# A three-layer gated graph network: the first state's sum moved to VectorE, and the borders between pairs rearranged

**Profiler page.** How to read it: one execution, slowest core, us unless ns; L and a number is a source line. 1 busy time by engine, 2 the same in 40 slices (tenths; PEclk the granted TensorE clock), 3 DMA queues, 4 the chain that set the end, 5 groups by cost and what they waited for, 6 DMA issues and landing times.

```text
span 1766.5 us, 37303 instructions
## 1 busy us (share of the span) xinstructions
PE 1691.8 (96%) x13739; PEld 1343.5 (76%) x13739; DVE 1549.4 (88%) x2801; ACT 1279.8 (72%) x2502; POOL 1034.7 (59%) x820
## 2 busy tenths in 40 slices
PE   7899999999999999999999999999999999999997
PEld 5677878777777787777778787777777878787776
DVE  6999889898988989889898898989889898898877
ACT  5777776867777677777777768677777777767665
POOL 4557466475655647566475655647556475664643
PEclk9999999999999999999999999999999999999998
DMA  4334333433343434343343333333434343333231
GB/s 149 84 73 108 72 85 92 95 92 94 60 109 83 102 81 88 89 90 90 92 100 86 71 96 96 96 84 66 114 74 106 78 91 90 84 92 76 43 85 49
DMA packets 337870, 154.80 MB, mean 88 GB/s; under 512 B 270672, under 2 KB 321104, under 8 KB 337744
## 3 DMA queue, kind: packets, MB, share of 16 engines
q1 hardware_dynamic: 337744, 152.88, 36.5%
HBM read 69.47 MB, written 16.78 MB: 49 GB/s over the span
## 4 chain that ended last, share of the span: by engine, by line
PE 65%; DVE 11%; POOL 10%; ACT 5%; issue 5%; DMA 3%; SPq 0%; DVEq 0%; ACTq 0%; POOLq 0%
PE agg_ps L1344 8%; PE agg_ps L1346 8%; PE b_ps L1297 5%; PE b_ps L1299 5%; PE b_ps L1300 5%; PE p_ps L1297 3%; PE p_ps L1300 3%; PE p_ps L1299 3%; PE a_ps L1300 3%; PE a_ps L1297 3%; PE a_ps L1299 3%; DVE r_sb L977 3%; POOL nat_lo L518 3%; POOL prod_sb L470 3%; PE bn_ps L1299 2%
## 5 line engine op out<-in xcount | busy, mean ns | idle before, releaser
L482 POOL TENSOR_TENSOR ta_lo<-ta_sb,ta_hi 128x256 f16<-128x256 f32 x384 | 307.1, 802 | 239.9 <-ACT ta_hi L613 237.8
L1344 PE MATMUL agg_ps<-mask,nat_hi 128*128 128x512 f16 x768 | 291.2, 379 | 5.6 <-DMA nat_lo<-hT_lo 5.6
L1346 PE MATMUL agg_ps<-mask,nat_lo 128*128 128x512 f16 x768 | 291.1, 379 | 0.0
L488 POOL TENSOR_TENSOR th_lo<-th_sb,th_hi 128x512 f16<-128x512 f32 x96 | 115.8, 1206 | 256.6 <-ACT th_hi L618 256.6
L476 POOL TENSOR_TENSOR hT_lo<-hT,hT_hi 128x1024 f16<-128x1024 f32 x95 | 206.4, 2173 | 92.4 <-ACT hT_hi L608 92.4
L1297 PE MATMUL b_ps<-th_hi,wh_hi 128*128 128x256 f16 x576 | 157.5, 273 | 32.2 <-DVE p_ps L1009 30.8
L637 ACT ACTIVATE n_sb<-n_sb,bih_sb,gate_unscale 128x512 f32<-128x512 f32 (+1 forms) x193 | 156.0, 809 | 40.5 <-DVE n_sb L962 40.4
L922 DVE SCALAR_TENSOR_TENSOR ta_sb<-agg_ps,c_sb 128x256 f32<-128x256 f32 x192 | 80.6, 420 | 113.1 <-ACT agg_hi L646 113.1
L613 ACT ACTIVATE ta_hi<-ta_sb 128x256 f16<-128x256 f32 x384 | 160.0, 417 | 0.9
L608 ACT ACTIVATE hT_hi<-hT 128x1024 f16<-128x1024 f32 x95 | 100.6, 1059 | 82.1 <-DVE hT L987 82.1
L1299 PE MATMUL b_ps<-th_lo,wh_hi 128*128 128x256 f16 x576 | 157.2, 273 | 0.0
(11 more groups left out here) (237 smaller groups left out, 6080.1 us busy)
## 6 DMA issues: line engine op xcount, KB each, us to landing
adj_in<-adj SPq DMA_DIRECT2D x32, 1024.0 KB, 7.8
x_in<-x SPq DMA_DIRECT2D x32, 512.0 KB, 4.1
x_out<-x SPq DMA_DIRECT2D x32, 512.0 KB, 4.9
out<-x_out SPq DMA_DIRECT2D x31, 512.0 KB, 3.2
nat_hi<-hT_hi SPq DMA_TRANSPOSE x64, 3.1
nat_lo<-hT_lo SPq DMA_TRANSPOSE x64, 3.1
stage<-w_t SPq DMA_DIRECT2D x3, 256.0 KB, 5.7
stage<-wih_t SPq DMA_DIRECT2D x2, 384.0 KB, 4.2
```

What stands on the lines that cost most here:

```text
L482: pool.tensor_tensor(ta_lo[:, k, :], ta_sb[:, k, :], ta_hi[:, k, :], ALU.subtract).then_inc(ta_lo_ready[k], 1)
L488: pool.tensor_tensor(th_lo[:, 0:2, :], th_sb[:, 0:2, :], th_hi[:, 0:2, :], ALU.subtract).then_inc(th13_lo_ready, 1)
L1344: pe.matmul(agg_ps[:, j, :], nat_hi[m][:, j, c, :], mask[m][:, c, :], start=c == 0, stop=False)
L1346: mm = pe.matmul(agg_ps[:, j, :], nat_lo[m][:, j, c, :], mask[m][:, c, :], start=False, stop=c == SC - 1)
```

**Old kernel.**

| What | Value |
|---|---|
| median of 3 runs | 1766.97 us (1766.3 to 1768.28) |
| profiled execution, its own time | 1768.27 us |
| its span in the trace | 1766.5 us |
| TensorE matmuls busy | 1691.8 us, 96% |
| VectorE (DVE) busy | 1549.4 us, 88% |
| ScalarE (ACT) busy | 1279.8 us, 72% |
| GpSimd (POOL) busy | 1034.7 us, 59% |

**Task.**

```python
h = jnp.maximum(_layernorm(x, axis=-1), 0.0)
A = (adj != 0).astype(x.dtype)
for i in range(3):
    m = jnp.einsum('bnd,de->bne', h, weight[i])
    aggr = jnp.einsum('bst,bsd->btd', A, m)
    # gated cell
    gi = aggr @ w_ih.T + b_ih
    gh = h @ w_hh.T + b_hh
    i_r, i_z, i_n = jnp.split(gi, 3, axis=-1)
    h_r, h_z, h_n = jnp.split(gh, 3, axis=-1)
    r = jax.nn.sigmoid(i_r + h_r)
    z = jax.nn.sigmoid(i_z + h_z)
    n = jnp.tanh(i_n + r * h_n)
    h = (1.0 - z) * n + z * h
return x + h
```

**Change tried.** The sum of a pair's first states goes from GpSimd to VectorE, between the two operations of `weigh`, at the borders of pairs (the very first pair keeps its sum on GpSimd). At the two items where this happens, VectorE does both shared sums ahead of `renew`. GpSimd splits T1 ahead of `th24`. The statistics of the normalization move to the start of items 1 and 3, and their mean and variance to the middle. In the opening, VectorE's work and ScalarE's last weight parts are reordered.

```diff
@@ gpsimd
-            def sum_h0(p, m, first=False):
-
-                if not first:
-                    pool.wait_ge(h_new, items(p - 1, m))
-                pool.wait_ge(turned[m], turns(p, 0))
-                pool.tensor_tensor(state(m, 0, first)[:, :, :], hT_hi[m][0][:, :, :], hT_lo[m][0][:, :, :],
+            def sum_first(m):
+
+                pool.wait_ge(turned[m], turns(0, 0))
+                pool.tensor_tensor(hT[m][:, :, :], hT_hi[m][0][:, :, :], hT_lo[m][0][:, :, :],
                                    ALU.add).then_inc(h0_summed, 1)
...
             def item(p, q, first, last):
                 l, m = q // 2, q % 2
+                ta_low(p, q, T1)
                 th24_low(p, q)
-                ta_low(p, q, T1)
                 ta_low(p, q, T2)
                 if first and q % 2 == 0:
                     forms_low(l, 2)
-                if q == 0:
-                    sum_h0(p, 1)
-                if q == ITEMS - 1 and not last:
-                    sum_h0(p + 1, 0)
                 ta_low(p, q, T3)
@@ scalar
+                rawh_high_last()
+                raw_high_last(0)
                 copy_m5(0, 0)
@@ vector
+            def sum_h0(p, m):
+
+                dve.wait_ge(turned[m], turns(p, 0))
+                dve.tensor_tensor(h0T[m][:, :, :], hT_hi[m][0][:, :, :], hT_lo[m][0][:, :, :],
+                                  ALU.add).then_inc(h0_summed, 1)
+
-            def weigh(p, q, early):
+            def weigh(p, q, early, last=False):
...
                                          op0=ALU.mult, op1=ALU.subtract).then_inc(dif_ready, 1)
+                if q == ITEMS - 1:
+                    sum_h0(p + 1, 1)
+                if q == ITEMS - 2 and not last:
+                    sum_h0(p + 1, 0)
                 dve.wait_ge(z_sig[0][1], items(p, q))
...
-                ahead = q in (1 if first else 0, 3) and not last
-                offset = q in (2 if first else 1, 4) and not last
+                ahead = q in (1, 3) and not last
+                offset = q in (2, 4) and not last
                 g = q // 2
+                if ahead:
+                    dve.wait_ge(x_loaded[g], loads(p + 1))
+                    ln_statistics(g)
+                    dve.wait_ge(ln_stats, SC * graphs(p + 1, g))
                 dve.wait_ge(ta_lo_ready[T1], items(*ended))
...
-                weigh(*ended, first)
-                renew(*ended, first)
-                shared_sum(p, q)
+                weigh(*ended, first, last)
+                if q in (0, ITEMS - 1):
+                    shared_sum(p, q)
+                    shared_sum_n(p, q)
+                    renew(*ended, first)
+                else:
+                    renew(*ended, first)
+                    shared_sum(p, q)
                 if q < ITEMS - 1 or not last:
                     dve.wait_ge(th13_lo_ready, items(p, q))
                     th13_sum(*coming, early)
-                shared_sum_n(p, q)
+                if q not in (0, ITEMS - 1):
+                    shared_sum_n(p, q)
+                if ahead:
+                    ln_mean_var(g)
+                    dve.wait_ge(ln_aggr, SC * graphs(p + 1, g))
+                    ln_eps(g)
...
@@ the opening, before first_item
             rawh_low_top()
+            ta1_sum(0, 0)
+            low_agg(0, 0, 0)
             raw_low_top(0)
+            th13_sum(0, 0, True)
+            ta2_sum(0, 0)
+            low_agg(0, 0, 1)
+            th2_sum(0, 0, True)
+            th4_sum(0, 0, True)
+            ta4_sum(0, 0)
+            ta3_sum(0, 0)
```

More of the change, by code:

```diff
@@ L527, in first_item @@
             def first_item():
+                ta_low(0, 0, T1)
                 th24_low(0, 0)
-                ta_low(0, 0, T1)
                 ta_low(0, 0, T2)
+                rstd(0, 1)
                 formh_low(2)
@@ L537, in first_item @@
                 ta_low(0, 0, T4)
-                sum_h0(0, 1, True)
+                sum_first(1)
                 th13_low(0, 1)
@@ L560, in item @@
                     ln_lo(p + 1, m)
-                if q in (1 if first else 0, 3) and not last:
+                if q in (1, 3) and not last:
                     rstd(p + 1, q // 2)
@@ L575, in _ @@
             formh_low(0)
-            sum_h0(0, 0, True)
+            sum_first(0)
             form_low(0)
@@ L580, in _ @@
             form_low(1)
-            rstd(0, 1)
             first_item()
@@ L689, in gates_second @@
                                    ACT.Copy).then_inc(form_hi_ready, 1)
+                if weights:
+                    z_gate(c22_sb, 1, 1)
+                    z_gate(a_ps, 0, 0)
                 if not last:
@@ L693, in gates_second @@
                     th13_high(*following(p, q))
-                z_gate(c22_sb, 1, 1)
-                z_gate(a_ps, 0, 0)
+                if not weights:
+                    z_gate(c22_sb, 1, 1)
+                    z_gate(a_ps, 0, 0)
                 act.wait_ge(pre_ready[0][0], items(p, q))
@@ L719, in first_item @@
                 ln_hi(0, 1)
-                rawh_high_last()
-                raw_high_last(0)
                 act.activation(prod_sb[:, 1, :, :], prod_sb[:, 1, :, :], ACT.Copy,
                                scale=wx_scale[:, 0:1]).then_inc(wx_scaled, 1)
+                act.wait_ge(biases_ready, 2)
                 act.wait_ge(rz11_ready, 1)
@@ L838, in _ @@
             form_high(1)
-            act.wait_ge(biases_ready, 2)
             first_item()
@@ L1027, in first_item @@
             def first_item():
[L1028 to L1033, removed]
                 first_statistics(1)
@@ L1040, in first_item @@
                     make_form(0, k)
-                    if k == 2:
-                        ln_offset(0, 1)
+                rawh_low_last()
+                raw_low_last(0)
+                ln_offset(0, 1)
                 shared_sum(0, 0)
@@ L1046, in first_item @@
                 make_mask(1)
-                rawh_low_last()
-                raw_low_last(0)
                 corner_sum(0, 0)
@@ L1098, in item @@
                 if offset:
-                    ln_offset(p + 1, (q - 1) // 3 if not first else (q - 2) // 2)
+                    ln_offset(p + 1, (q - 2) // 2)
                 corner_sum(p, q)
@@ L1117, in item @@
                 pre_n(p, q, 1, 1, c22n_sb)
[L1118 to L1121, removed]
                 dve.wait_ge(n12_ready, items(p, q))
@@ L1124, in item @@
                 pre_n(p, q, 0, 1, pn_ps)
[L1125 to L1128, removed]
                 if l == LAYERS - 1 and not last:
@@ L1261, in _ @@
                               ALU.mult).then_inc(biases_ready, 1)
-            th13_sum(0, 0, True)
-            th2_sum(0, 0, True)
-            th4_sum(0, 0, True)
             dve.wait_ge(biases_ready, 2)
```

**After the run.** New time over old: 1.0065, so slower.

The changed kernel took 1778.88 us (median of 4, 1776.78 to 1781.38) against 1767.62 us before: 11 us slower, ratio 1.0065, 95% interval 1.0048 to 1.0082. The forecast was 1727 us.

The account below looks back on a forecast made before the run. TensorE was taken to bound the kernel, busy for 1691.8 of 1766.5 us, so only its waits could pay: 1766.97 - 30.8 - 9 - 4 = 1723, with some returning as other waits, forecast 1727 us, range 1717 to 1743.

Parts of the forecast that it names:

- 30.8 us (TensorE's waits for the shared sum): At the two items summing a pair's first state, starting the shared sum 2 us earlier removes 32 waits, 30.8 us.
- 9 us (for T1, a summand that GpSimd splits): GpSimd takes T1's `ta_lo` ahead of a longer operation, ending most of 11.4 us in 15 TensorE waits: 9 us off.
- 4 us (the opening): In the opening, half of the 7.8 us of waits for `agg_lo` was to go: 4 us off.
- some 4 us return: Some of the removed waiting was to return as other waits, raising the summed 1723 us to 1727.
- its lateness is harmless: At the two items, the later renewal was to cost nothing, the state being final and not read again by TensorE.
- The sum on VectorE: Behind the update's first operation at the two items, a sum estimated at 1.23 us from the row of that size.
- its wait for the turned halves: Slower case: VectorE's sum takes 3 us under collision and stands 1.2 us for turned halves, giving 1790 us; slower 0.05.
- VectorE's added work: The sums put on VectorE, 32 x 1.23 = 39 us, were to be about paid by the collisions it loses.
- The forecast's sum over removed waits: Over TensorE's waits in the whole kernel: 1766.97 - 30.8 - 9 - 4 = 1723 us.

**Why the prediction was wrong.**

**The main cause.** The forecast took 30.8 us (TensorE's waits for the shared sum), 9 us (for T1, a summand that GpSimd splits) and 4 us (the opening) off the time and let some 4 us return. What returned was ten times that, in a single kind of wait. The change puts the renewal of the state behind the two shared sums at two items of each pair. The state is then finished 1.7 us behind the shared sum's end (812.3 against 810.6 us in the timeline of a border), where before it was finished 0.6 us ahead of it (805.0 against 805.7). ScalarE and GpSimd split that state into its f16 parts next in their queues, so both stand still for it, and GpSimd's split of T4, another summand, which TensorE needs at that very item, stands behind. TensorE waited 40.3 us in 31 waits for it, more than the 23.7 us (30.8 - 7.1) of waits for the shared sum and the 9.2 us (11.4 - 2.2) of waits for T1 that went away. Two edits show it: with the renewal put ahead of the shared sums again the kernel took 1757.07 us and its trace had none of these waits; with the renewal left late and only T4 put ahead of the state's split on GpSimd it took 1756.13 us, again without them. The changed kernel took 1778.88, the kernel before 1767.62.

**The step that failed.** "The renewed state there is a final one, which TensorE doesn't read again, so its lateness is harmless." TensorE indeed doesn't read it. But the two engines that do read it work in order, and each had something for TensorE waiting behind. The question to put was not who reads the late value, but what stands in the queues of its readers behind it. The chain could be read in the trace of before, at a pair's last item (start us, duration us, operation):

```profile
786.62 0.69 DVE L1009 TENSOR_TENSOR p_ps<-b_ps,stage 128x512 f32<-128x512 f32 x1
787.86 2.13 POOL L476 TENSOR_TENSOR hT_lo<-hT,hT_hi 128x1024 f16<-128x1024 f32 x1 [0.64 <-ACT hT_hi L608]
789.96 0.67 POOL L482 TENSOR_TENSOR ta_lo<-ta_sb,ta_hi 128x256 f16<-128x256 f32 x1
791.30 0.27 PE L1297 MATMUL b_ps<-th_hi,wh_hi 128*128 128x256 f16 x1
```

The shared sum ended at 787.3 us, GpSimd's split of T4, right behind that of the state, at 790.6, and TensorE came to the place that needs T4 at 791.3. That left 0.7 us, and the renewal was moved by 2.3 us against the shared sum (from 0.6 us ahead of its end to 1.7 us behind it).

**What was right.** The sum on VectorE was put at 1.23 us and took 1.25 on average (30 of them); its wait for the turned halves (the two parts that the DMA turns) came to 9.2 us in 16 waits, and the shared sum behind it was still earlier than before. VectorE's added work was paid by lost collisions: busy 1545.1 us against 1549.4, the renewal 1.23 us on average instead of 1.59. The wait for the shared sum fell from 30.8 to 7.1 us, and 9.2 of the 11.4 us for T1 went away with its new order on GpSimd, which no run has alone. These gains are real: the kernel with only T4 put ahead is 11.5 us faster than the one before (1767.62 - 1756.13). It is still far from 1727: TensorE waits 12.9 us in it for the corner sum (a partial result of VectorE that stands behind ScalarE's split of the late state), and 7.3 us for the shared sum, and its second pair begins 3.8 us later than before (155.3 against 151.5 us). The forecast's sum over removed waits assumed that nothing new would end last where the old wait stood.

On the collisions, the Trainium skill says in "SBUF — State Buffer", section "SBUF: two separate sides", that VectorE and GpSimd share a port pair, that an operation of VectorE with two inputs in SBUF and one of GpSimd that reads SBUF exclude each other, and that the later one blocks fully. The trace of before agrees: GpSimd's sum ends at 802.35 us, VectorE's product, begun beside it at 800.50, ends 1.08 us after that, where alone it takes 1.22.

**The opening.** A gain of 4 us was expected (half of TensorE's 7.8 us of waits for `agg_lo`, which stayed at 7.7 us) and 5.0 us were lost up to the second pair. The first item did end earlier (the second begins at 51.5 instead of 52.9 us), but the second then stood: TensorE's stretches of 56 to 74 us after the change (us, then busy time and count of PE, PEld, DVE, ACT, POOL, the granted clock, DMA share, GB/s)

```profile
56.00:62.00 6.00, 1.14 (x9) 0.81 (x9) 5.83 (x12) 3.04 (x7) 1.18 (x1) 0.87 0.53 202
62.00:68.00 6.00, 4.99 (x27) 3.68 (x28) 5.80 (x10) 3.75 (x8) 2.41 (x3) 0.56 0.00 0
68.00:74.00 6.00, 5.15 (x48) 4.38 (x46) 4.53 (x10) 2.76 (x6) 3.87 (x3) 1.00 0.64 45
```

and before:

```profile
56.00:62.00 6.00, 2.70 (x22) 1.77 (x21) 5.65 (x12) 5.34 (x11) 2.73 (x3) 1.00 0.56 210
62.00:68.00 6.00, 6.00 (x57) 5.36 (x55) 5.83 (x8) 4.67 (x10) 2.30 (x3) 1.00 0.00 0
68.00:74.00 6.00, 6.00 (x56) 5.29 (x54) 5.88 (x13) 3.16 (x6) 2.77 (x2) 1.00 0.63 90
```

They hold 84 matmuls against 135. After the change TensorE was busy for 1.14 of 6 us, and in the next 6 us its granted clock was 0.56, so for most of them at the lower of its two levels, 1.2 GHz. GpSimd's sum of the second graph's first state, which waits for the turned halves, began at 53.80 us instead of 52.15; VectorE stood 3.3 us for it, and TensorE 3.0 us for the summand `th` that is formed from it. With the old opening under the changed borders the kernel took 1776.36 us, 2.5 us less than with the change, in ranges that overlap, and its second pair began 1.3 us earlier. With the new opening and only T4 put ahead the second pair began 1.2 us earlier (155.3 against 156.5), and TensorE's wait for T4 at the border inside the first pair was 1.5 us. What cost the rest of the 5.0 us was not taken apart.

**The end.** The last pair and the end took 2.9 us more. With the renewal ahead of the shared sums the stretch from the last item's start to the end was 30.2 us in the trace, against 30.1 before and 33.0 after the change (33.0 too with only T4 moved), so this is the late renewal as well, in a single trace of each: in the last item there is no sum of a first state, but the order was changed there too.

**What to carry to other kernels.**

When an operation is put off because its consumer is not the bottleneck, list for each engine that reads its result what stands behind that read in the same queue, and compare the delay with the slack of those, not with that of the reader. A removed wait is worth no more than the distance to the next thing that ends at that place: here T4 had 0.7 us of slack before the change, and after it the corner sum came only 0.7 us ahead of T4 (done at 815.5 against 816.2 us in the timeline of a border). And moving work between two engines that hinder each other shifts every later meeting of the two, so an edit that only makes an operation earlier can cost more than it frees.

**What the runs showed of the hardware that was not expected.**

An edit that moved one 0.55 us gate on ScalarE ahead of a 1.06 us split, at two items of a pair, made three groups of VectorE's operations 63 us longer in all (two of them from 0.42 to 0.70 and from 0.41 to 1.27 us on average) and the kernel 25 us slower (1781.59 against 1756.13 us), although neither VectorE nor GpSimd had any work more. The operations of these two groups that met a split on GpSimd ended 0.28 us after it, all 30 of the one group and 29 of 96 of the other.
